# Splitting the quantization steps and moving a gate's row transposes by one key block in an attention kernel

**Profiler page.** The page is one execution under the profiler, slowest core; times in us unless marked ns, Lnnn a source line. Parts: engine busy times, 40 slices in busy tenths (PEclk is TensorE's granted clock), DMA queues, the critical chain, the costliest instruction groups (busy, mean ns, idle before and its releaser), DMA issues.

```text
span 1601.6 us, 17865 instructions; the slowest of 8 cores (1585.2 to 1601.6 us)
## 1 busy us (share of the span) xinstructions
PE 1140.9 (71%) x5200; PEld 470.9 (29%) x5200; DVE 573.6 (36%) x1086; ACT 719.7 (45%) x905; POOL 300.1 (19%) x412
## 2 busy tenths in 40 slices
PE   0335537445465559988978987888788888888886
PEld 0112212212222225434434333333333333333332
DVE  0484472553825553146247127222621011100000
ACT  0121221211302124453454475467447777787775
POOL 1440330413414441022022022011200000000000
PEclk9867757668576555765986987998798998899998
DMA  7110000100101111111011011001000000000000
GB/s 116 53 38 3 26 27 0 40 14 14 40 0 66 66 60 34 33 57 49 7 47 41 7 59 41 7 21 40 20 8 20 14 14 14 14 27 14 7 14 14
DMA packets 24463, 47.46 MB, mean 30 GB/s; under 512 B 4272, under 2 KB 7472, under 8 KB 24368
## 3 DMA queue, kind: packets, MB, share of 16 engines
q0 software_dynamic: 8816, 20.98, 5.1%
q1 hardware_dynamic: 15552, 25.34, 4.9%
HBM read 40.54 MB, written 8.39 MB: 31 GB/s over the span
## 4 chain that ended last, share of the span: by engine, by line
PE 36%; DVE 24%; ACT 19%; issue 8%; POOL 5%; DMA 5%; DVEq 1%; ACTq 0%; POOLq 0%; SPq 0%
ACT eT L774 16%; PE Oa L788 4%; PE pm L551 4%; PE pm L534 3%; PE Ob L792 3%; DVE t_r L430 3%; PE pm L581 3%; DVE t_b L433 3%; PE sT L729 3%; DMA xst<-x 3%; PE pm L842 3%; PE pm L846 2%; DMA w8n<-w 2%; DVE t_g L428 2%; DVE bnst L240 2%
## 5 line engine op out<-in xcount | busy, mean ns | idle before, releaser
L774 ACT ACTIVATE eT<-sT 128x1024 bf16<-128x1024 f32 (+1 forms) x576 | 549.2, 953 | 301.3 <-PE sT L735 165.4
L788 PE MATMUL Oa<-eT,v_aug 128*65 128x512 bf16 (+1 forms) x576 | 245.0, 426 | 2.6
L792 PE MATMUL Ob<-eT,v_aug 128*65 128x512 bf16 (+1 forms) x576 | 232.1, 407 | 0.0
L729 PE MATMUL sT<-qT,kTa 64*128 64x512 bf16 x448 | 189.3, 432 | 40.8 <-ACT eT L774 39.1
L735 PE MATMUL sT<-qT,kTa 64*128 64x512 bf16 x448 | 192.1, 438 | 0.0
L891 POOL DMA_DIRECT2D out<-outs x32 | 24.4, 763 | 780.9 <-DVE outs L884 653.0
L827 DVE TENSOR_TENSOR wpr<-Oa,gT 64x512 bf16<-64x512 f32 x32 | 21.8, 683 | 395.1 <-PE Ob L792 394.5
L301 PE MATMUL sT<-Wqk,xnK 128*128 128x512 bf16 x256 | 110.8, 611 | 47.3 <-ACT xnK L289 41.4
L729 PEld LDWEIGHTS sT<-qT,kTa 64*128 64x128 bf16 x448 | 40.6, 95 | 232.3 <-issue 229.8
L788 PEld LDWEIGHTS Oa<-eT,v_aug 128*65 128x65 bf16 x576 | 68.7, 119 | 114.7 <-issue 103.3
L581 PE MATMUL pm<-xnq,wqT 128*128 128x512 bf16 x256 | 74.3, 443 | 24.4 <-DVE g1s L586 19.4
(11 more groups left out here) (122 smaller groups left out, 1581.7 us busy)
## 6 DMA issues: line engine op xcount, KB each, us to landing
xst<-x SPq DMA_DIRECT2D x96, 256.0 KB, 2.8
xres<-xr POOLq DMA_DIRECT2D x32, 256.0 KB, 3.6
out<-outs POOLq DMA_DIRECT2D x32, 256.0 KB, 2.8
Wqk<-wq POOLq DMA_DIRECT2D x1, 1024.0 KB, 13.1
Wqk<-wk POOLq DMA_DIRECT2D x1, 1024.0 KB, 24.9
Wv<-wv POOLq DMA_DIRECT2D x1, 1024.0 KB, 30.0
w8n<-w POOLq DMA_DIRECT2D x4, 256.0 KB, 2.6
wscb<-wsc SPq DMA_DIRECT2D x4, 0.5 KB, 5.2
```

The costliest lines, as they stand in the source:

```text
L729: t.matmul(sT[par][:, o:o + w], kTa[0:64, P, 128 * jb:128 * jb + 128], qT[P][0:64, qb + o:qb + o + w], start=True, stop=True), waits=w0)
L774: s.activation(eT[pe3][:].rearrange("p (b n) -> p b n", b=2)[:, :, o:o + w], sT[par][:].rearrange("p (b n) -> p b n", b=2)[:, :, o:o + w], ...
L788: sc.emit("tensor", lambda t: t.matmul(Oa[:, o:o + w], v_aug[:, jb, 65 * hA:65 * hA + 65], eT[pe3][:, o:o + w], start=(jb == 0), stop=(jb ...
L792: c_av = sc.emit("tensor", lambda t: t.matmul(Ob[:, o:o + w], v_aug[:, jb, 65 * hB:65 * hB + 65], eT[pe3][:, 512 + o:512 + o + w], start=( ...
```

**Starting point.**

| what | before |
|---|---|
| median of 3 runs | 1600.64 us (1598.93 to 1606.02) |
| profiled execution: its time, span of its slowest core | 1603.18 us, 1601.6 us |
| spans of the eight cores | 1585.2 to 1601.6 us |
| PE busy | 1140.9 us (71%) |
| ACT busy | 719.7 us (45%) |
| DVE busy | 573.6 us (36%) |
| POOL busy | 300.1 us (19%) |

**Reference program.**

```python
xn = _layernorm(x)
qkv = einsum('bsd,de->bse', xn, qkv_weights)          # q, k, v; 16 heads of 64
a = softmax(causal(q @ k.T / sqrt(64)))
s = a @ v
x_scale = maximum(max(abs(xn), -1), 1e-6) / 127.0     # one scale for a row
x_q = clip(round(xn / x_scale), -128, 127)
g = silu((x_q @ weight_q.T) * x_scale * weight_scale + bias)
out = x + s * g
```

**Patch.**

`emit_tile_a2_quant` gets an argument `parts`: part 0 is the first two VectorE operations of a half tile (and the GpSimd copy), part 1 the other two. In the queue of chunks 4 to 7 each half tile becomes two steps in place of one, 8 more steps for a chunk (before 49 with the q projection). And for pairs with more than four key blocks the second gating piece (`ga2`) is emitted ahead of block 2 in place of block 1.

```diff
-    def emit_tile_a2_quant(i, halves=(0, 1)):
+    def emit_tile_a2_quant(i, halves=(0, 1), parts=(0, 1)):
...
         for h2 in halves:
             off = 512 * h2
+            if 0 in parts:
...
+                sc.emit("vector", lambda v, off=off, inv=inv, txn=txn:
+                        v.tensor_scalar_mul(
+                    t_g[:], txn[:, off:off + 512], inv), waits=wg, inc="dv")
+                sc.emit("vector", lambda v, off=off, inv=inv, txn=txn:
+                        v.scalar_tensor_tensor(
+                    t_r[:], txn[:, off:off + 512], inv, t_g[:],
+                    ALU.mult, ALU.subtract), inc="dv")
+            if 1 in parts:
+                sc.emit("vector", lambda v: v.scalar_tensor_tensor(
+                    t_b[:], t_r[:], 0.5, t_g[:], ALU.is_ge, ALU.add),
+                    waits=(("ac", dep["g1_free"]), ("po", dep["z_po"])), inc="dv")
+                sc.emit("vector", lambda v, i=i, h2=h2: v.scalar_tensor_tensor(
+                    a2_xq(i, h2), t_r[:], -0.5, t_b[:], ALU.is_le, ALU.subtract),
+                    inc="dv")
...
             elif kind == "qa":
-                steps.append(lambda i=tiles[j]: emit_tile_a2_quant(i, (0,)))
+                steps.append(lambda i=tiles[j]: emit_tile_a2_quant(i, (0,), (0,)))
+                steps.append(lambda i=tiles[j]: emit_tile_a2_quant(i, (0,), (1,)))
             elif kind == "qb":
-                steps.append(lambda i=tiles[j]: qq2(i))
+                steps.append(lambda i=tiles[j]: emit_tile_a2_quant(i, (1,), (0,)))
+                steps.append(lambda i=tiles[j]: emit_tile_a2_quant(i, (1,), (1,)))
...
-            pops_at = (0, 1, 2, 3) if njb <= 4 else (0, 1, 3, 4)
+            pops_at = (0, 1, 2, 3) if njb <= 4 else (0, 2, 3, 4)
```

More of the change, by code:

```diff
@@ L416, in emit_tile_a2_quant @@
             off = 512 * h2
[L417 to L440, removed]
+            if 0 in parts:
+                if i >= 4 * NMERGE:
+                    w = [("pe", dep["a2buf_rd"].get(a2k(i), 0)),
+                         ("pe", dep["xnK_rd"][i % 2]), ("pe", dep["ktmp_rd"][i % 2])]
+                    sc.emit("gpsimd", lambda g, off=off, i=i, h2=h2, txn=txn:
+                            g.tensor_copy(a2_xn(i, h2), txn[:, off:off + 512]),
+                            waits=tuple(w), inc="po")
+                inv = stat[:, 5:6] if i < 4 * NMERGE else statq[:, i, 0:1]
+                if i < 4 * NMERGE:
+                    wg = (("pe", dep["a2buf_rd"].get(a2k(i), 0)),)
+                else:
+                    wg = (dep["a2_x32"],) if h2 == 0 else ()
+                sc.emit("vector", lambda v, off=off, inv=inv, txn=txn:
[5 more added lines that the diff above has]
+                    ALU.mult, ALU.subtract), inc="dv")
@@ new lines, in emit_tile_a2_quant @@
+            if 1 in parts:
[5 more added lines that the diff above has]
+                    inc="dv")
+                dep["a2q_h"].setdefault(i, {})[h2] = sc.cnt["dv"]
+                dep["a2qpo_h"].setdefault(i, {})[h2] = sc.cnt["po"]
```

**Predicted.** TensorE is the limit or waits for VectorE where projections are mixed in; in the last two chunks ScalarE's exponentials and TensorE take turns. Terms of 8 and 12 us, 20 off 1600.6, give 1581 us, range 1562 to 1600.

**Outcome.** New time over old: 0.9801, so faster.

The median is 1567.3 us (1563.76 to 1582.1, 10 runs) against 1600.5 us before (1597.94 to 1606.02, 10 runs): 33 us less, a ratio of 0.9801 with a 95% interval of 0.9774 to 0.9829.

A forecast was written before the change was run, and what follows sets the result against it.

The forecast's parts named there:

- all the waits that the prediction listed: TensorE's waits ahead of row transposes, 27.2 us, and behind quantization bursts, 18.7 and 18.1; full removal gives about 1560 us.
- The gate move: In the attention chunks' gates: row transposes behind one more score pair save 0.3 us at each of 28 gates, 8 us.
- The split: In VectorE's queue: smaller quantization bursts about halve TensorE's waits behind copies and cut some behind output operations, 12 us.
- The way to end slower: At block 2: the wait only moves there, TensorE at lower clock, 28 gates lose 0.4 us each, 1612 us; slower 0.08.

**Why the prediction was right, with two terms too small.**

The forecast was 1581 us with a range of 1562 to 1600; 1567.3 us was measured. Both parts of the change gain, as forecast, and each was put too low: 8 and 12 us were said, and each alone measured about 20. That the time stayed inside the range was in part luck: the two gains added, 39 us, would have ended at about 1561.6 us, just below it, and the mechanism given for the second part is not the one that the runs show. One number of the reasoning is also off: removing all the waits that the prediction listed (27.2, 18.7 and 18.1 us) would give about 1537 us, and 1555 without the last, where 1560 was said.

**The main cause.** Neither part removes work; together they let attention run in time that stood idle. Moving the row transposes alone took the kernel from 1599.98 to 1580.41 us, splitting the quantization steps alone to 1580.68 us, both together to 1567.3 us. In the mean of the eight cores, over chunks 1 to 7, both together took 31.3 us off, and 24.7 of these are time in which TensorE showed no matmul; the other 6.6 are the same matmuls running shorter. ScalarE's idle time ahead of the exponentials fell from 301.3 to 256.4 us on the slowest core.

**The gate move: right place, step mis-sized.** The prediction said that ScalarE loses 1 us of idle time at each of 28 gates, but that TensorE sets the pace just behind and gains only the time of one pair of score matmuls, 0.3 us. That step failed. The exponential that runs 1.5 us earlier also frees the score buffer that block 3 waits for; in a gate of chunk 6 these scores started 5.06 us behind the gate's first product before (0.38 us of that waiting for the exponential), and 4.21 us after the change. Of these 0.85 us the prediction had the 0.22 of the score pair; it left out the 0.38 of the buffer, and most of the rest is a value matmul that took 0.56 us at a falling clock before and 0.38 after. With the move alone a gate measures 0.7 us over all, not 0.3. The prediction had also named 27.2 us of TensorE's waits ahead of the transposes as what the gain would come out of. With the move alone they fell by about 4 us in the mean of the eight cores (25.2 to 21.0), for a gain of 20. And with the transposes one block later still, at block 3, that wait fell from 27.2 to 1.7 us and the kernel took 1613.16 us: the scores' wait for a free buffer rose from 39.1 to 84.7 us, TensorE's matmuls ran longer, in chunk 1 above all, at a lower clock, and how the loss divides between the two is open.

**The split: right sign, wrong mechanism.** The prediction said that shorter bursts of VectorE operations halve TensorE's waits for the copies out of the transposes' PSUM tile. In the mean of the eight cores all waits for VectorE to free that tile went only from 41.8 to 36.4 us with the split alone (to 28.6 with both parts): those behind the output operations nearly went (19.0 to 3.6), but those behind the copies, which were to halve, rose (22.8 to 32.8). With an empty step behind each whole half tile (a step that emits nothing, so that one more unit of attention stands there) they fell as far, to 36.8, for a third of the gain. What counted, as far as the runs show, is that VectorE is the limit while a chunk is quantized: in chunk 5 it was busy for 31.11 of 39.18 us, with TensorE at 27.72. The split lets 27 units of attention run in that stretch instead of 19, for 4.8 us more, and these 8 units took 10.5 us where they stood. Over the four chunks with projections this reckoning gives 13.5 of the 17.7 us that they gained. By TensorE's own rows, though, only 5.8 of the split's 19.3 us over chunks 1 to 7 are less idle time; 13.5 are the same matmuls running shorter, and the granted clock rose in the same stretches (0.74 to 0.81 in chunk 5). Whether the clock is a cause of its own or only follows from the fuller stretch was not tested. The prediction did say that the extra steps spread the work over more units; it gave that no gain. Room alone (those empty steps) was worth 7 us, the split without more steps 4 us by the medians (0.4%), and both 19. The same 8 empty steps behind the tiles, which only put the projections later, were worth nothing (ratio 1.0002).

Two regimes of one kernel, one with VectorE as the limit and one with ScalarE and TensorE, are what the Trainium skill has in mind in "Perfetto Trace Analysis", section "Optimization Strategy": where the most-contended engine changes over time, interleaving the regimes may help. The trace agrees: VectorE is busy for 31.11 of 39.18 us in the one, and for 3.84 of 31.72 us in the other.

**The sum.** The two terms do not add: 39 us alone, 33 us together. In the mean of the eight cores, over chunks 1 to 7, the time in which TensorE shows no matmul fell by 11.4 us with the move, 5.8 with the split and 24.7 with both, but its busy time for the same matmuls fell by 10.5, 13.5 and only 6.6 us. So together there is less idle time, but the matmuls ran longer than in either part alone; in chunk 3 the granted clock was 0.84 before, 0.87 with the move, 0.84 with the split and 0.81 with both. Why the clock is granted so is open; no run changed it alone.

**The way to end slower** that the prediction named, transposes ahead of block 2's scores with TensorE on at a lower clock, for 1612 us, did not come. With the transposes one block later still a loss came, 1613.16 us; but not evenly at every gate, as the prediction had it: 8.1 of the 15.2 us lost in the mean of the cores lie in chunk 1, with 4 of the 28 gates. That the two times are near each other shows little.

**What to carry to other kernels.**

With two score buffers, as here, a piece of serial side work belongs behind the matmuls that the next engine is waiting for, but not behind a buffer that it has yet to free; the wait ahead of the side work said little here about which place is best. Where a stretch is limited by an engine that the main loop does not need (VectorE here), give it smaller pieces and more turns of the main loop; each measured 0.4% here, and both together 1.3%. And measure the parts of a change alone before adding them: here two gains of 20 us made 33.

**What the runs showed of the hardware.**

TensorE's granted clock falls to half just behind this kernel's gates, after the stretch in which TensorE waited and did the tiny row transposes. Three stretches of 5 us from a gate's first product, in chunk 6 before (the eighth number is the granted clock, as above):

```profile
1353.50:1358.50 5.00, 3.33 (x24) 2.11 (x22) 1.57 (x3) 3.20 (x4) 0.00 (x0) 0.92 0.00 0
1358.50:1363.50 5.00, 4.94 (x16) 1.31 (x16) 2.27 (x8) 3.78 (x4) 0.00 (x0) 0.50 0.00 0
1363.50:1368.50 5.00, 4.83 (x21) 1.29 (x20) 0.00 (x0) 4.21 (x5) 1.49 (x2) 0.90 0.35 105
```

and after:

```profile
1289.34:1294.34 5.00, 3.87 (x30) 2.50 (x27) 1.57 (x3) 4.22 (x5) 0.00 (x0) 0.93 0.00 0
1294.34:1299.34 5.00, 5.00 (x21) 1.28 (x19) 2.27 (x8) 3.76 (x4) 0.81 (x2) 0.73 0.00 0
1299.34:1304.34 5.00, 4.16 (x20) 1.15 (x18) 0.00 (x0) 4.54 (x6) 0.68 (x1) 1.00 0.38 105
```

Before, the second stretch ran wholly at 0.50, the lower level (1.2 GHz), with 16 matmuls in a TensorE that shows busy; after, at 0.73. The fall itself came at much the same place, about 4.2 us behind the first product before and 4.3 after; the scores of block 3 come behind it before (+5.06) and ahead of it after (+4.21), so a small part of the 0.85 us at this gate is the clock's.

The Trainium skill describes, for another kernel, such an oscillation between half and full clock from short idle spells between groups of matmuls ("TensorE: Matmul & The Clock Gate", section "A second HAM failure mode: psum-queue depth-cycling"). These rows agree with the oscillation; that the idle spells cause it here was not tested.

This gate is one of the strongest. In the mean of the four gates and eight cores the second stretch has 0.64 before and 0.72 after in chunk 6, but 0.67 before and after in chunk 7. With the transposes at block 3 it has 0.55 in chunk 6 and 0.50 in chunk 7: of these three kernels the slowest is the one with the lowest clock behind its gates.
